# Sparse convolutional attention: sharing the copies of z between two engines, and other places for u, y and the feed-forward phases

## The chip, the cores and the metric

The kernel runs on 1 core of a Trainium2 chip, as one program. The metric is the device time of one execution in microseconds; less is better. Engines are named as in the profile: PE is TensorE (PEld its weight loads), DVE is VectorE, ACT is ScalarE, POOL is GpSimd, SP is SyncE.

## The reference, cut to what matters

Input x has 8 sequences of 512 tokens of 128 features, all fp32. Four layers follow each other, each added to x after a layer norm:

```python
x = x + attn_a(layernorm(x))   # sparse convolutional attention, 16 heads of 64
x = x + ffn(layernorm(x))      # routing to 64 slots, a gated update, attention among slots, back to tokens
x = x + attn_b(layernorm(x))   # causal attention with rotary positions, 16 heads of 64
x = x + ffn(layernorm(x))      # the same feed-forward again
```

The change lies in the first layer. There the 512 tokens are 32 rows of 16; a query sees its own row and the two rows before it, causally, and the first token (48 + 1 keys):

```python
sim  = einsum('bhnid,bhnjd->bhnij', q * 64**-0.5, k_windows)      # n: row, i: query in it, j: 49 keys
attn = softmax(masked sim)
attn = einsum('gh,bhnij->bgnij', w_th, attn)                       # heads mixed
out  = einsum('bhnij,bhnjd->bhnid', attn, v_windows) @ w_out + b_out
```

## The kernel before

The first part of the kernel, here called the convolution (lines 718 to 1387), folds the weights so that for each head the scores are a product of u and the normalised tokens, where u is the tokens times a folded query and key matrix, and the output is a sum over heads of z times a folded value and output matrix (cmat). So each batch (one sequence, `it` 0 to 7) needs: 16 products u, one for each head; scores; softmax; transposed probabilities (probT); z, tokens weighted by the probabilities, for each head; and y, the sum over the heads of z times cmat.

A batch is eight groups of four rows. The work of a batch runs in 12 steps (`STEPS`), and four engines run the same list of steps, each in its own queue in program order, tied by semaphores. In step s:

- TensorE (`step`, L1123): scores of group s (s < 8, 17 matmuls); y of the previous batch (s < 4, 32 matmuls; `pe_y`); in step 6 the next batch's token transposes, in steps 8 to 10 the next batch's u (`U_BESIDE`, three matmuls for each head, `pe_u`); four transposes of the probabilities of group s-3; z of group s-4 (`pe_z`, eight matmul instructions into two banks). After step 11 the next batch's windows are transposed (`pe_wt`, 16 transposes).
- VectorE (`step`, L1358): maxima and shift of group s, sums of group s-1, in step 4 the statistics of the next batch, in step 5 its normalisation, in step 6 its tokens out of the bank, then the copies of z of group s-4 out of the two banks (`keep_z`), then the residual addition of y.
- ScalarE (`batch`, L1189): the exponential of group s, in step 6 the next batch's tokens out of the bank, in steps 8 to 10 the copies of u (`keep_u`), then the copy of probT of group s-3 (`keep_probT`), and after step 11 half of the window copies (`keep_wt`; VectorE does the other half).
- GpSimd (`batch`, L1264): the division of group s-1 by its sums; after group 3 the next batch's norm and a bias; in step 8 the next batch's windows.

z and y go through a ring of two banks (`zring`), u, tokens and windows through another ring of two (`front`): TensorE may fill a bank again only when its copy is done. z of a group fills both banks, one for each half `bl` of the row pairs; z of the next group waits for both copies. z lies in SBUF as head by token, so a copy writes runs of 16 elements.

The feed-forward layer is cut into 24 phases for two batches together (`k`), numbered j, each with small pieces on some of the engines: `ffn_pe`, `ffn_act`, `ffn_pool` and `ffn_dve` (L454 to L705). Three of its first four calls run inside the convolution, spread over three batches from it = 2 on: 0 to 2 are the statistics and normalisation; 3 and 4 transposes of two halves of the tokens and their copies (ScalarE, VectorE); 5 a product and gelu; 6 logits and their eight largest; 7 replaces these; 8 subtracts the largest on GpSimd (L583) and takes exponentials on ScalarE (L545); 9 sums on VectorE and scales on GpSimd; 10 sums over tokens (L482); 11 and 12 a transpose and gates, 12 and 13 tanh on ScalarE; 14 to 21 new slots, their attention and output weights; 22 and 23 the output (L532). One bank serves all of them, one phase after the other (`fring`). `SIDE` says where a phase runs: key (batches since the call began, place), where place s is the end of step s and place s + 0.5 is inside it, for TensorE just behind y, for VectorE behind the sums and ahead of z, for ScalarE behind the exponential, for GpSimd behind the division. `PREP_AT` and `CAST_AT` do the same in batch 1 for preparations of weights.

After the last batch come y of batch 7 with the last phases, and from about 601 us on the rotary attention and the remaining feed-forward calls, which the change doesn't touch.

Of the kernel before, what the change touches and what calls it, by code (L numbers as in the profile page):

```python
# [80 lines left out]
def hybrid_block(nc, x_in, w_qkv, w_out, b_out, w_th, wqkv_b, wo_b, slot_init, w1, b1, w2, b2, tau, Wih, Whh,  # L81
# [64 lines left out]
    with ExitStack() as whole:  # L146
# [571 lines left out]
        with ExitStack() as ctx:  # L718
# [297 lines left out]
            def pe_y(pe, it, t):  # L1016
# [14 lines left out]
                if t % 2:  # L1031
# [5 lines left out]
            U_BESIDE = {GROUPS: range(0, 5), GROUPS + 1: range(5, 10), GROUPS + 2: range(10, H)}  # L1037
# [6 lines left out]
            SIDE = {(0, 8): 0, (0, 9): 1, (0, 10): 2, (1, 0): 3, (1, 1.5): 4, (1, 1): 5, (1, 2): 6, (1, 3): 7, (1, 4): 8,  # L1044
                    (1, 5): 9, (1, 6): 10, (1, 7): 11, (1, 8): 12, (1, 9): 13, (1, 10): 14, (1, 11): 15,
                    **{(2, s + (0.5 if m else 0)): 16 + 2 * s + 1 - m for s in range(TILES) for m in range(2)}}
# [10 lines left out]
            def run_batches(eng, begin, step, between, finish):  # L1057
# [11 lines left out]
                finish(B - 1)  # L1069

# [10 lines left out]
            with nc.Block() as block:  # L1081
# [23 lines left out]
                def _(pe):  # L1105
# [17 lines left out]
                    def step(it, s, before, more):  # L1123
                        if s < GROUPS:
                            pe_scores(pe, it, s)
                        if before is not None:
                            pe_y(pe, before, s)
# [7 lines left out]
                        if 0 <= s - Z_LAG < GROUPS:  # L1135
                            pe_z(pe, it, s - Z_LAG)
                        conv_side(pe, ffn_pe, prep_pe, it, s)
# [10 lines left out]
                def _(act):  # L1148
# [33 lines left out]

                    def keep_probT(it, g):

                        act.wait_ge(s_pt[g % 4], it * (GROUPS // 4) + g // 4 + 2)
                        nc.scalar.activation(probT[:, g % 2, :, :, :].rearrange("p a b c -> p (a b c)"),
                                             bank[TB][:, :], ACT.Copy).then_inc(s_ptk, 1)

                    def batch(it, more):  # L1189
                        for s in range(STEPS):  # L1190
# [11 lines left out]
                            if 0 <= s - PT_LAG < GROUPS:  # L1202
                                keep_probT(it, s - PT_LAG)
                            conv_side(act, ffn_act, lambda eng, j: None, it, s)
# [85 lines left out]
                def _(dve):  # L1290
# [43 lines left out]
                    def keep_z(it, g):  # L1334
                        tokens = z[:, :, 1 + GROUP * g * QROW:1 + GROUP * (g + 1) * QROW]\
                            .rearrange("p h (r b q) -> p r b h q", r=2, b=2)
                        for bl in range(2):
                            key = ("z", g, bl)
                            zring.wait_full(dve, key, it)
                            zring.free(nc.vector.tensor_copy(  # L1340
                                tokens[:, :, bl, :, :],
                                bank[ZB[zring.slot(key)]][:, :].rearrange("p (r h q) -> p r h q", r=2, q=QROW)), key)
# [622 lines left out]
```

How the kernel before makes its waits and increments, by code:

```python
    def wait_full(self, eng, key, it):  # L47
        s, nth = self.at[key]
        eng.wait_ge(self.full[s], it * self.per[s] + nth + 1)
# [6 lines left out]
    def wait_empty(self, eng, key, it):  # L56
        s, nth = self.at[key]
        eng.wait_ge(self.empty[s], it * self.per[s] + nth + 1)
# [1 line left out]
    def wait_freed(self, eng, key, it):  # L60
        s, nth = self.at[key]
        eng.wait_ge(self.empty[s], it * self.per[s] + nth + 2)
# [102 lines left out]
        def alone(eng, semaphore, count):  # L165
            if not isinstance(count, int):
                count = eng.to_reg(count)
            eng.wait_ge(s_x, 16)
            eng.wait_ge(semaphore, count)
# [31 lines left out]
            def pool_rstd(self, pool, call):  # L203
                n = self.n
                alone(pool, self.moments, call * n + n)
                _, moments, spread, rstd = self.bufs
                nc.gpsimd.tensor_scalar(spread[:, 0:n], moments[:, 0:n, 1], EPS, 1.0, ALU.add, ALU.mult)\
                    .then_inc(self.spread, 1)
                pool.wait_ge(self.spread, call + 1)
                nc.gpsimd.tensor_tensor(rstd[:, 0:n], spread[:, 0:n], power[:, 0:n], ALU.pow).then_inc(self.rstd, 1)
# [1 line left out]
            def pool_apply(self, pool, call, src, dst):  # L212
                _, moments, _, rstd = self.bufs
                pool.wait_ge(self.rstd, call + 1)
                for t in range(self.n):
                    ins = nc.gpsimd.tensor_scalar(dst(t), src(t), moments[:, t, 0:1], rstd[:, t:t + 1],
                                                  ALU.subtract, ALU.mult)
```

## Time and profile before

| | before |
|---|---|
| median of 3 runs, us | 1517.89 (1517.88 to 1518.11) |
| the profiled execution, us | 1518.67 |
| its span, us | 1516.9 |
| PE busy in the span | 1366.9 (90%) |
| DVE, ACT, POOL busy | 934.9 (62%), 772.3 (51%), 374.8 (25%) |
| mean granted TensorE clock | 0.956 |

The span is the time from the first to the last instruction; the execution's own time also holds what lies before and after it. Matmuls are pipelined and overlap in the records, so a PE that is busy all the time is not PE at its peak. An engine's line in a timeline ends, in brackets, with the time it sat idle just before and with what ended that. The clock is in parts of the full 2.4 GHz; the lower level is 0.5 (1.2 GHz), and a value between them is a mean over a stretch in which both were granted.

### The profile page before, as it was taken

The numbers are of one execution on the slowest core, as the hardware profiler recorded it, in microseconds if no ns is written. First come the engines' busy times: TensorE is split into PE (matmuls) and PEld (weight loads), VectorE is DVE, ScalarE is ACT, GpSimd is POOL, SyncE is SP. The second block draws the span as 40 slices with busy tenths as digits, with TensorE's granted clock in tenths as the row PEclk, the third lists the DMA queues.
The fourth block names the chain that finished last, engine by engine and source line by source line (L and its number), as shares of the span: only waits on it lengthen the run. The fifth ranks groups of instructions, "written<-read, shape, count | busy, mean of one in ns | idle before, by whom it ended". The sixth has DMA issues, their size and how long they took to land.

```text
span 1516.9 us, 27018 instructions
## 1 busy us (share of the span) xinstructions
PE 1366.9 (90%) x10138; PEld 1053.2 (69%) x10138; DVE 934.9 (62%) x2299; ACT 772.3 (51%) x2000; POOL 374.8 (25%) x402
## 2 busy tenths in 40 slices
PE   5998999899989997789999999999899999899974
PEld 4777778686868686567766766767667677667652
DVE  3346353635544564789677777776685786686633
ACT  3342433324241421477667476677576676676731
POOL 1113122203121320423222312332232232223000
PEclk8799999999999999799999999999999999999995
DMA  6510000000000000201101101111011011001000
GB/s 182 81 49 29 1 1 2 0 1 1 1 1 1 1 2 0 84 29 57 43 36 43 50 35 40 39 63 50 15 57 43 29 57 57 29 36 49 16 0 14
DMA packets 38480, 50.20 MB, mean 33 GB/s; under 512 B 7696, under 2 KB 19792, under 8 KB 37968
## 3 DMA queue, kind: packets, MB, share of 16 engines
q1 hardware_dynamic: 36736, 47.16, 9.5%
q8 instruction: 82, 1.34, 0.4%
q10 hardware_dynamic: 1616, 1.32, 0.3%
q14 instruction: 46, 0.38, 0.1%
HBM read 10.70 MB, written 4.19 MB: 10 GB/s over the span
## 4 chain that ended last, share of the span: by engine, by line
PE 33%; DVE 13%; ACT 9%; issue 3%; POOL 2%; DMA 0%; SPq 0%; DVEq 0%; POOLq 0%; PEldq 0%
PE bank L1643 7%; PE bank L1595 6%; PE bank L1625 6%; ACT r_prob L1709 4%; DVE r_ntop L1819 4%; PE bank L1669 4%; PE bank L1578 3%; PE bank L1574 2%; DVE r_by_cos L1810 2%; ACT r_probT L1725 1%; DVE r_kT L1801 1%; ACT r_straight L1700 1%; POOL r_crossed L1756 1%; DVE r_xn L224 1%; ACT r_ctxT L1720 1%
## 5 line engine op out<-in xcount | busy, mean ns | idle before, releaser
L1709 ACT ACTIVATE r_prob<-bank,r_ntop 128x512 f32<-128x512 f32 (+3 forms) x512 | 264.4, 526 | 260.7 <-DVE r_ntop L1819 259.2
L1819 DVE TENSOR_REDUCE r_ntop<-bank 128x1 f32<-128x512 f32 (+3 forms) x512 | 220.5, 482 | 55.6 <-PE bank L1603 54.7
L1756 POOL TENSOR_TENSOR r_crossed<-r_crossed,rope_sb 128x512 f32<-128x512 f32 x128 | 174.6, 1367 | 215.3 <-DMA r_crossed<-r_straight 215.0
L1595 PE MATMUL bank<-r_kT,r_qT 64*128 64x256 f32 (+1 forms) x1536 | 196.0, 374 | 29.5 <-ACT r_prob L1709 29.4
L1625 PE MATMUL bank<-ident,r_prob 128*128 128x128 f32 x1280 | 188.5, 283 | 9.2 <-DVE r_probT L1839 5.6
L1595 PEld LDWEIGHTS bank<-r_kT,r_qT 64*128 64x128 f32 x1536 | 128.3, 191 | 68.9 <-issue 62.3
L1625 PEld LDWEIGHTS bank<-ident,r_prob 128*128 128x128 f32 x1280 | 143.0, 142 | 41.8 <-issue 17.6
L1643 PE MATMUL bank<-r_probT,r_vals 128*64 128x512 f32 (+3 forms) x1024 | 151.7, 438 | 0.0
L1180 ACT ACTIVATE prob<-shifted 128x392 f32<-128x392 f32 x64 | 34.5, 539 | 209.8 <-DVE shifted L1325 209.8
L1340 DVE COPY z<-bank 128x512 f32<-128x512 f32 x128 | 81.4, 678 | 96.5 <-PE bank L1009 96.5
L1256 POOL TENSOR_TENSOR prob<-prob,inv 128x392 f32<-128x392 f32 x64 | 54.4, 850 | 348.8 <-DVE inv L1332 348.8
L981 PEld LDWEIGHTS bank<-win,u 128*128 128x128 f32 x1024 | 129.5, 200 | 0.6
L1643 PEld LDWEIGHTS bank<-r_probT,r_vals 128*64 128x64 f32 x1024 | 68.2, 136 | 88.8 <-issue 78.4
L981 PE MATMUL bank<-win,u 128*128 128x49 f32 x1024 | 126.6, 279 | 0.0
L1027 PE MATMUL bank<-cmat,z 128*128 128x128 f32 x1024 | 121.5, 277 | 0.0
L1810 DVE TENSOR_TENSOR r_by_cos<-r_straight,rope_sb 128x512 f32<-128x512 f32 x128 | 117.5, 918 | 3.1 <-ACT r_straight L1700 3.0
L1775 POOL TENSOR_SCALAR r_inv_wide<-r_inv 128x512 f32<-128x512 f32 x64 | 39.5, 617 | 315.4 <-DVE r_inv L1829 315.0
L1027 PEld LDWEIGHTS bank<-cmat,z 128*128 128x128 f32 x1024 | 117.0, 192 | 0.1
L1725 ACT ACTIVATE r_probT<-bank 128x512 f32<-128x512 f32 x192 | 108.3, 608 | 0.4 <-PE bank L1625 0.4
L1709 ACT ACTIVATION_READ_ACCUMULATOR r_prob<-bank,r_ntop 128x1 f32 x512 | 102.7, 201 | 0.0
L1168 ACT ACTIVATE u<-bank 128x512 f32<-128x512 f32 x128 | 76.1, 598 | 41.1 <-PE bank L953 35.8
L1853 DVE TENSOR_TENSOR r_ctxT<-bank,r_ctxT 128x512 f32<-128x512 f32 x64 | 43.9, 686 | 85.7 <-PE bank L1643 84.7
(245 smaller groups left out, 2366.0 us busy)
## 6 DMA issues: line engine op xcount, KB each, us to landing
r_crossed<-r_straight SPq DMA_DIRECT2D x256, 128.0 KB, 2.0
wqkv_sb<-in_L_attn_a_w_qkv_dram SPq DMA_DIRECT2D x1, 1536.0 KB, 7.8
wide<-in_L_attn_b_wqkv_dram SPq DMA_DIRECT2D x3, 512.0 KB, 3.5
out_dram<-x SPq DMA_DIRECT2D x6, 256.0 KB, 2.8
unmixed<-cmat SPq DMA_DIRECT2D x8, 128.0 KB, 3.1
wide<-unmixed SPq DMA_DIRECT2D x1, 1024.0 KB, 4.9
mixed<-wide SPq DMA_DIRECT2D x1, 1024.0 KB, 4.5
cmat<-mixed SPq DMA_DIRECT2D x8, 128.0 KB, 6.0
```

Of the source, the lines that this page charges most:

```text
L981: ins = nc.tensor.matmul(dst[:, s * KEYS:(s + 1) * KEYS], u[:, hf, r, :, :].rearrange("p h q -> p (h q)"), win[:, r, 0:KEYS], start=False, ...
L1027: ins = nc.tensor.matmul(dst[:, (t % 2) * D:(t % 2 + 1) * D], z[:, h, t * P:(t + 1) * P], cmat[:, h, :], start=(h == 0), stop=(h == H - 1 ...
L1168: front.free(nc.scalar.activation(u[:, h // HALF, :, h % HALF, :], by_row(bank[FB[front.slot(("u", h))]]), ACT.Copy), ("u", h))
L1340: zring.free(nc.vector.tensor_copy(tokens[:, :, bl, :, :], bank[ZB[zring.slot(key)]][:, :].rearrange("p (r h q) -> p r h q", r=2, q=QROW)) ...
L1595: nc.tensor.matmul(dst[e][:, at + lo:at + hi], qT[rows[e], p, t * P:(t + 1) * P], kT[rows[e], p, lo:hi], start=(at + lo == 0), stop=False, ...
L1625: ins = nc.tensor.transpose(PB[pring.slot(key)][:, at:at + P], prob[:, p % 2, e, OFF[t] + k * P:OFF[t] + (k + 1) * P], ident[:, :])
L1643: ins = nc.tensor.matmul(CB[0][e * DH:(e + 1) * DH, k * P:N], vals[:, k, h * DH:(h + 1) * DH], probT[:, p % 2, e, OFFT[k]:OFFT[k] + w], st ...
L1709: ins = nc.scalar.activation(prob[:, p % 2, e, OFF[t]:OFF[t] + w], SB[sring.slot((p, n, e))][:, at:at + w], ACT.Exp, bias=ntop[:, p % 2, e ...
L1725: ins = nc.scalar.activation(probT[:, p % 2, e, OFFT[k]:OFFT[k] + 512], PB[pring.slot(key)][:, :], ACT.Copy)
L1756: nc.gpsimd.tensor_tensor(crossed[:, g % C, :], crossed[:, g % C, :], rope_sb[:, 1, :], ALU.mult)\
L1810: nc.vector.tensor_tensor(by_cos[:, g % Y, :], straight[:, g % A, :], rope_sb[:, 0, :], ALU.mult)\
L1819: ins = nc.vector.tensor_reduce(ntop[:, p % 2, e, t:t + 1], SB[sring.slot((p, n, e))][:, at:at + w], AX_X, ALU.max, negate=True)
```

## The change

Four edits, all in the convolution's order of work; every matmul, copy and addition stays, with the same operands.

1. The two copies of z of a group: the half `bl` = 0 stays on VectorE, `bl` = 1 goes to ScalarE, behind its copy of probT.
2. u of the next batch: 2, 6 and 8 heads in steps 8, 9 and 10 instead of 5, 5 and 6 (`U_BESIDE`, for TensorE and ScalarE).
3. In TensorE's step, y of the previous batch goes from behind the scores to behind z, that is behind the phase at place s + 0.5, and in step 3 behind the transposes of group 0.
4. Other places for the feed-forward phases (`SIDE`, for four engines): 0 to 2 move from the ends of steps 8, 9, 10 into them; 3 from the end of step 0 to step 11 of the batch before; 4 and 5 from step 1 to step 0; 6 and 7 from the ends of steps 2 and 3 into steps 1 and 2; 8 from the end of step 4 to the end of step 2; 9 from the end of step 5 into step 3; 10 from the end of step 6 to the end of step 4; 11 from 7 to 6; 12 from 8 to 9; 13 from the end of step 9 into step 10. 14 to 23 keep their places.

```diff
-            U_BESIDE = {GROUPS: range(0, 5), GROUPS + 1: range(5, 10), GROUPS + 2: range(10, H)}
+            U_BESIDE = {GROUPS + 0: range(0, 2), GROUPS + 1: range(2, 8), GROUPS + 2: range(8, 16)}
...
-            SIDE = {(0, 8): 0, (0, 9): 1, (0, 10): 2, (1, 0): 3, (1, 1.5): 4, (1, 1): 5, (1, 2): 6, (1, 3): 7, (1, 4): 8,
-                    (1, 5): 9, (1, 6): 10, (1, 7): 11, (1, 8): 12, (1, 9): 13, (1, 10): 14, (1, 11): 15,
-                    **{(2, s + (0.5 if m else 0)): 16 + 2 * s + 1 - m for s in range(TILES) for m in range(2)}}
+            SIDE = {(0, 8.5): 0, (0, 9.5): 1, (0, 10.5): 2, (0, 11.5): 3, (1, 0.5): 4, (1, 0): 5, (1, 1.5): 6, (1, 2.5): 7,
+                    (1, 2): 8, (1, 3.5): 9, (1, 4): 10, (1, 6): 11, (1, 9): 12, (1, 10.5): 13, (1, 10): 14, (1, 11): 15,
+                    (2, 0.5): 16, (2, 0): 17, (2, 1.5): 18, (2, 1): 19, (2, 2.5): 20, (2, 2): 21, (2, 3.5): 22, (2, 3): 23}
...
+            def tokens(g, bl):
+                return z[:, :, 1 + GROUP * g * QROW:1 + GROUP * (g + 1) * QROW]\
+                    .rearrange("p h (r b q) -> p r b h q", r=2, b=2)[:, :, bl, :, :]
+
+            def z_bank(key):
+                return bank[ZB[zring.slot(key)]][:, :].rearrange("p (r h q) -> p r h q", r=2, q=QROW)
...
                     def step(it, s, before, more):
                         if s < GROUPS:
                             pe_scores(pe, it, s)
-                        if before is not None:
-                            pe_y(pe, before, s)
                         conv_side(pe, ffn_pe, prep_pe, it, s + 0.5)
...
                         if 0 <= s - Z_LAG < GROUPS:
                             pe_z(pe, it, s - Z_LAG)
+                        if before is not None:
+                            pe_y(pe, before, s)
                         conv_side(pe, ffn_pe, prep_pe, it, s)
...
+                    def keep_z(it, g):
+                        key = ("z", g, 1)
+                        zring.wait_full(act, key, it)
+                        zring.free(nc.scalar.activation(tokens(g, 1), z_bank(key), ACT.Copy), key)
...
                             if 0 <= s - PT_LAG < GROUPS:
                                 keep_probT(it, s - PT_LAG)
+                            if 0 <= s - Z_LAG < GROUPS:
+                                keep_z(it, s - Z_LAG)
                             conv_side(act, ffn_act, lambda eng, j: None, it, s)
...
                     def keep_z(it, g):
-                        tokens = z[:, :, 1 + GROUP * g * QROW:1 + GROUP * (g + 1) * QROW]\
-                            .rearrange("p h (r b q) -> p r b h q", r=2, b=2)
-                        for bl in range(2):
-                            key = ("z", g, bl)
-                            zring.wait_full(dve, key, it)
-                            zring.free(nc.vector.tensor_copy(
-                                tokens[:, :, bl, :, :],
-                                bank[ZB[zring.slot(key)]][:, :].rearrange("p (r h q) -> p r h q", r=2, q=QROW)), key)
+                        key = ("z", g, 0)
+                        zring.wait_full(dve, key, it)
+                        zring.free(nc.vector.tensor_copy(tokens(g, 0), z_bank(key)), key)
```

## Rows read from the trace of the kernel before

**Rows 1.** Busy time (instructions) by engine after the convolution, clock, DMA share, GB/s.
```profile
601.00:1517.00 916.00, 829.49 (x6345) 607.31 (x6344) 638.15 (x1513) 574.41 (x1624) 240.74 (x233) 0.95 0.11 40
```

**Rows 2.** The same view: PE, PEld, DVE, ACT, POOL busy, PEclk; batches 1 to 5, 7.
```profile
107.41:177.38 69.97, 63.81 (x458) 53.26 (x456) 36.54 (x92) 24.71 (x44) 18.68 (x17) 0.95 0.05 16
...
177.38:200.14 22.76, 22.76 (x205) 22.71 (x203) 7.71 (x17) 2.16 (x4) 2.55 (x3) 1.00 0.01 1
200.14:217.05 16.91, 15.03 (x122) 12.56 (x119) 13.39 (x36) 4.79 (x12) 5.03 (x6) 1.00 0.00 1
217.05:239.98 22.93, 21.20 (x110) 14.12 (x109) 10.23 (x32) 13.13 (x24) 11.53 (x15) 1.00 0.00 1
239.98:266.47 26.49, 25.70 (x224) 24.62 (x222) 10.19 (x27) 6.13 (x9) 2.55 (x3) 1.00 0.01 1
266.47:288.25 21.78, 18.15 (x140) 15.17 (x138) 17.54 (x59) 6.15 (x14) 7.90 (x8) 0.92 0.00 1
288.25:313.94 25.69, 22.91 (x125) 15.73 (x124) 9.88 (x22) 14.00 (x29) 3.44 (x5) 1.00 0.00 0
...
313.94:382.05 68.11, 62.50 (x452) 51.84 (x449) 35.22 (x94) 21.66 (x46) 19.84 (x26) 1.00 0.00 1
382.05:456.91 74.86, 67.67 (x486) 56.24 (x483) 37.70 (x106) 26.29 (x50) 13.90 (x16) 0.95 0.00 1
...
525.01:582.30 57.29, 50.83 (x422) 44.40 (x419) 36.49 (x103) 15.42 (x28) 10.90 (x12) 1.00 0.01 2
```

**Rows 3.** Who waited for whom: TensorE, 52.73 to 582.30; total, times, longest.
```profile
PE bank L1009 <- DVE z L1340: 17.6, 25, 1.5
PE bank L994 <- ACT probT L1186: 12.9, 9, 3.4
PE bank L953 <- ACT u L1168: 3.2, 4, 1.2
PE bank L514 <- ACT sc_exp L566: 2.8, 2, 1.4
PE bank L468 <- DVE wide L608: 2.4, 3, 0.8
...
PE bank L526 <- ACT ynT L574: 0.7, 2, 0.4
...
PE bank L532 <- DVE x L703: 0.7, 2, 0.3
```

**Rows 4.** The page's costliest groups: the copies of z and of u.
```profile
L1340 DVE COPY z<-bank 128x512 f32<-128x512 f32 x128 | 81.4, 678 | 96.5 <-PE bank L1009 96.5
...
L1168 ACT ACTIVATE u<-bank 128x512 f32<-128x512 f32 x128 | 76.1, 598 | 41.1 <-PE bank L953 35.8
```

**Rows 5.** Batch 2 in order of time: start, duration, instruction, idle before.
```profile
205.23 1.26 DVE L1340 COPY z<-bank 128x512 f32<-128x512 f32 x2
...
206.64 1.13 PE L1009 MATMUL bank<-probT,winT 64*128 64x256 f32 x8 [0.48 <-DVE z L1340]
...
215.99 1.13 PE L1009 MATMUL bank<-probT,winT 64*128 64x256 f32 x8 [0.91 <-DVE z L1340]
...
218.71 0.50 PE L953 MATMUL bank<-xqT_high,amat_high 128*128 128x512 f32 x1
...
219.52 0.39 PE L953 MATMUL bank<-xqT_high,amat_high 128*128 128x512 f32 x1
...
236.41 1.13 PE L1009 MATMUL bank<-probT,winT 64*128 64x256 f32 x8 [1.47 <-DVE z L1340]
```

**Rows 6.** The same view of batch 3.
```profile
277.59 1.06 ACT L545 ACTIVATE wide<-wide 128x1024 f32<-128x1024 f32 x1 [6.73 <-POOL wide L583]
...
279.69 0.63 PE L994 MATMUL bank<-ident,prob 128*128 128x128 f32 x4 [3.14 <-ACT probT L1186]
...
303.39 0.50 PE L953 MATMUL bank<-xqT_high,amat_high 128*128 128x512 f32 x1 [1.23 <-ACT u L1168]
```

**Rows 7.** The same view: GpSimd's normalisation for the feed-forward, in batch 2.
```profile
232.60 6.23 POOL L216 TENSOR_SCALAR rows<-x,fn_moments,fn_rstd 128x128 f32<-128x128 f32 x8
```

## The prediction, made before the change was run

> **What bounds the kernel now.** I read the engines' busy shares, then the windows, then who waited for whom, then the order of time around each long wait. The change touches only the convolution; what comes after it, 916 us from 601 on, runs the same instructions [rows 1], so I cost the convolution alone, 52.73 to 582.30, eight batches, 0 to 7. There TensorE is busy for 51 to 68 us of the 57 to 75 that a batch takes (batches 1 to 7 [rows 2]): it is the bound, and what can be won is its waits and the stretches at the lower clock level. Batch 2 has little feed-forward work and takes 62.60 us in three stages: steps 0 to 3, 22.76 (TensorE busy throughout), steps 4 to 7, 16.91 (1.88 idle), steps 8 to 11 with the next batch's window transposes, 22.93 (1.73 idle). Batch 3, with feed-forward phases 3 to 15, takes 26.49, 21.78 and 25.69; in its middle stage 3.63 us are idle and the clock is 0.92 on average. Batch 5 is batch 3 again with a mean clock of 0.95; batch 4 (phases 16 to 23 and 0 to 2) takes 68.11 [rows 2], and batch 6 repeats batch 4.
>
> The waits of TensorE by their releasers [rows 3]: 17.6 us for VectorE's copy of z (25 times), 12.9 for ScalarE's copy of the transposed probabilities (9 times), 3.2 for u copies, 2.8, 2.4, 0.7 and 0.7 for feed-forward steps. About 40 us in all; the lower clock after the longest ones adds a few.
>
> **Part 1, z copies shared.** Removed from VectorE: 64 copies at 678 ns; added to ScalarE: 64 copies from a PSUM bank, of the same size, scattered in runs of 16 as the u copies are, whose row gives 598 ns [rows 4]. TensorE's product z(g+1) needs both copies of z(g). Today they follow each other, so it waits 1.26 us and more after VectorE gets to them; afterwards each engine does one.
> - Step 5: z(1) waits 0.48 [rows 5] since VectorE comes to z(0) at 205.23, after the statistics. ScalarE would be at its half a microsecond earlier, VectorE would end at about 205.9: the 0.48 goes. But the next transpose (step 6) hangs on the chain statistics, normalisation, shift, exponential, ScalarE's copy, which no part of this shortens, so most of it is given back; I keep 0.1.
> - Step 7: z(3) waits 0.91 [rows 5]. One copy less is 0.6 to 0.7; with the earlier shift, 0.9 gained.
> - Step 11: z(7) has only z(6) ahead of it and waits 1.47 [rows 5]. With one copy and its semaphores 0.80 stays: 0.67 gained.
> What ScalarE's new wait holds up: behind it on ScalarE's queue stand the u copies (steps 8 to 10), the exponential of the next step and, in step 11, the first window copy. TensorE fills the next u bank for 0.8 us after z (a head begins at 218.71, the next at 219.52 [rows 5]), and the copy takes 0.6, so I cost this at nothing; if that cover is gone it is 0.6 us in each of three steps of seven batches, 12.6 us.
> The bounds of one copy on ScalarE, from the rows next to it: 0.598 (u) and 0.678 (as slow as on VectorE); I take 0.598, the same engine and pattern. Between them lie 0.08 us, at three places of eight batches 2 us.
> The Trainium skill, "ScalarE: Activation LUTs", Rules for kernel authors, budgets about 0.3 us for an activation and 0.83 ns for each element. An estimate from it for 512 elements is 0.72 us, against the 0.598 of the row; with it the time would come out some 3 us higher, near 1488. The row decides.
>
> **Part 2, u as 2, 6, 8 heads instead of 5, 5, 6.** The same 48 products and 16 copies. The two-bank ring costs a wait after each pair inside a group and none at its end, where transposes and z give ScalarE time: six such waits now, five then, 0.25 us. The windows copy on GpSimd and the normalisations stand ahead of step 9 by several microseconds either way.
>
> **Part 3, y last in its group.** In steps 0 to 2 this changes the order against feed-forward phases only; in step 3 the first transpose goes ahead of y(3), so its copy is ready sooner. No wait stands there today: nothing by itself.
>
> **Part 4, places of the phases.** TensorE's work on them is unchanged; what matters is what lies between a phase and the next that needs its result.
> - Phases 4 and 5 were neighbours, and 5 waited 0.8 [rows 3]. Now y(0), over 3 us, lies between: 0.8 gained in batches 3, 5, 7. Phase 3 goes to step 11 of the batch before, ahead of z(7), into the 0.80 that stays there: its 0.4 comes free.
> - Phases 8 to 10 stood in steps 4 to 6. There ScalarE sits for 6.73 us at its exponential, until GpSimd's subtraction ends; the step's own exponential and the probability copy queue behind, and TensorE waits 3.14 [rows 6]. In steps 0 to 3 a step lasts 5.7 us (a quarter of 22.76) because of y, in steps 4 to 7 4.2 (of 16.91). I walked it: logits at the start of step 1, maxima done before step 2, replacement by 5.7 us into step 2, subtraction by 7.7, exponential by 8.8, sums' weights on VectorE and GpSimd by 12.3, and TensorE's sums at the end of step 4, about 15. Step 3's exponential is held up by 0.1, which its transposes three steps later don't feel. So the middle stage loses its long wait and its low clock and gains 1.6 us of TensorE work in step 4 that covers VectorE's normalisation. I get 17.0 for the stage against 21.78 [rows 2]: 4.8.
> - Phases 12 and 13 delay the u copies by 0.4 and 1.23 (the second in [rows 6]); now they follow each other ahead of eight heads and cost about 1.15: 0.45 gained.
> - In batches 4 and 6, phases 16 and 17, 20 and 21, 22 and 23 were neighbours: 1.4, 0.35 and 0.35 each time [rows 3]. Half of a pair now stands ahead of y: 2.1 a batch.
>
> **The sum**, gains in us. Batch 0: 0.9 (step 7), 0.1, 0.67, 0.25, about 2.0. Batch 1, whose preparation phases stay where they are and keep the 3.4 us wait (the longest of the 12.9 [rows 3]): 2.3 (the z copies ahead of them on VectorE, one window copy). Batch 2: 2.0. Batch 3: 1.1 (stage one, with phase 3), 4.8, 1.0 (z(7) 0.3 beyond what phase 14 hides, 0.45, 0.25), 6.9. Batch 4: 2.0 + 2.1 = 4.1. Batch 5: as 3, with more of the low clock, 7.8. Batch 6: 4.1. Batch 7, no u to hide anything: 1.1, 1.6, 1.3, about 4.0. Together 33.2. The profiled execution took 1518.67 (span 1516.9 and 1.8 around it): 1485.5. It is 0.78 above the median of the runs shown, so 1485 (1484.7) in those terms.
>
> **Rivals.**
> 1. The feed-forward chain only moves its wait: ScalarE held at the subtraction in step 2, GpSimd late with a normalisation, and TensorE stops one step later. For it: the chain of some ten microseconds on four in-order queues is as long as before. Against: y fills the steps so that TensorE needs none of the chain for two of them, 11 us. Then only parts 1 and 2 count, about 16 us: 1502. Chance 0.10. A variant: phase 3 in step 11 waits for GpSimd, which needs 6.23 us for the rows' normalisation [rows 7]; ended at 238.83 today, it would be 4 us too late there if its statistics were not also moved up. I see it done 4 us ahead of need; each microsecond missed costs 3 in all.
> 2. ScalarE comes late to its half of z, behind exponentials and u copies, and TensorE waits for it as it did for the second copy on VectorE: the z part of all batches is lost and with it the cover in steps 8 to 10, some 12 us: 1497. For it: 3.2 us of waits for u already show that ScalarE paces steps 8 to 10 [rows 3]. Chance 0.11.
> 3. Slower: the clock falls in steps 8 to 10. After the 3.14 us wait it was below full for part of a stage (0.92 [rows 2]). If the sharper ping-pong of eight heads lowered it, TensorE's 21.20 us of work in the last stage would run at half level (1.2 GHz); half of that stage at it costs 10.6 us, in seven batches 74: 1485 + 74 = 1559. It decides once over 4.7 us a batch are lost. Against: with waits of 1.47 and a ring that pauses after every pair, the clock of that stage is 1.00 [rows 2]. Chance 0.03. The Trainium skill, "TensorE: Matmul & The Clock Gate", A second HAM failure mode: psum-queue depth-cycling, tells of just this, small idle times between groups of products that cycle through banks and a clock that swings; this trace does not agree.
>
> **How the numbers follow.** Forecast case 0.70 (1479 to 1491); better, where batch 1 also keeps its clock and step 6 gains too, 0.05 (1476); rival 1 0.10, rival 2 0.11, rival 3 0.03, nothing measurable 0.01. The range of 8 in 10 is 1478 to 1499: it takes in rival 2 and the 2 us of the copy, and leaves out rivals 1 and 3 and the best case. A change of 0.2% is about what a measurement can tell from none: faster 0.95, same 0.01, slower 0.04 (rival 3, and 0.01 taken from rival 1 for its variant at its worst).
>
> **What would show it.** VectorE's z copies 64 instead of 128, as many on ScalarE at about 0.6 us; waits of TensorE for VectorE's z below 5 us in all and for ScalarE's below 10; batch 2 near 60.6, batch 3 near 67, batch 4 near 64; no wait of 3.14 in batches 3 and 5 and a clock of 1.00 there; phase 3's transposes straight after z(6). Wrong if batches 3 and 5 stay above 71, if a wait for GpSimd's rows stands in step 11, or if steps 8 to 11 of batch 2 get longer than 22.9. All of it fails if the time after 601 changes by more than a microsecond.

## The result, and the profile after

The changed kernel takes **1474.17 us** (median of four runs, 1471.41 to 1478.58) against 1517.89 before: a ratio of 0.9715, 95% interval 0.9691 to 0.9739. The profiled execution took 1474.11 with a span of 1472.3; TensorE is busy for 1348.9 us of it (92%), VectorE 891.5 (61%), ScalarE 806.1 (55%), and the mean granted clock is 0.965. The forecast was 1485, in a range from 1478 to 1499: faster, as said, but 3.8 us below the range.

First the windows of after by batch and stage, cut as in [rows 1, 2] (columns: stretch, length, busy PE, PEld, DVE, ACT, POOL, PEclk, DMA share, GB/s): batch 1; batch 2 in three stages; batch 3 in three stages; batches 4, 5 and 7; everything behind.

```profile
98.39:165.78 67.39, 64.32 (x459) 53.72 (x457) 30.37 (x84) 29.07 (x52) 18.65 (x17) 0.95 0.05 16
165.78:188.48 22.70, 22.70 (x204) 22.66 (x202) 7.53 (x16) 2.66 (x6) 2.55 (x3) 1.00 0.01 1
188.48:204.16 15.68, 14.73 (x123) 12.34 (x120) 11.72 (x33) 5.68 (x14) 5.04 (x6) 1.00 0.01 2
204.16:226.05 21.89, 21.40 (x115) 14.52 (x114) 7.28 (x27) 16.29 (x30) 11.57 (x15) 1.00 0.00 1
226.05:251.15 25.10, 25.10 (x220) 24.14 (x218) 12.92 (x45) 7.11 (x10) 5.17 (x5) 1.00 0.01 2
251.15:267.30 16.15, 16.15 (x139) 13.79 (x137) 12.43 (x37) 5.62 (x13) 5.72 (x7) 1.00 0.00 1
267.30:291.82 24.52, 22.83 (x126) 15.87 (x125) 7.44 (x18) 17.41 (x34) 3.46 (x5) 1.00 0.00 1
291.82:354.80 62.98, 61.64 (x455) 51.90 (x453) 30.22 (x86) 25.96 (x55) 19.91 (x26) 1.00 0.00 1
354.80:420.58 65.78, 64.10 (x482) 53.81 (x480) 32.79 (x98) 30.24 (x57) 14.35 (x16) 1.00 0.00 1
...
483.55:536.36 52.81, 49.70 (x418) 43.63 (x415) 31.19 (x95) 19.26 (x35) 11.34 (x12) 1.00 0.00 1
536.36:1472.30 935.94, 846.48 (x6493) 623.45 (x6489) 639.62 (x1526) 576.20 (x1630) 242.17 (x235) 0.95 0.11 39
```

In batch 3's middle stage, 21.78 us with 3.63 idle and a clock of 0.92 before, TensorE has work for all of its 16.15 us at full clock. The batches, from the first score product of one to that of the next, in us:

| | b0 | b1 | b2 | b3 | b4 | b5 | b6 | b7 | sum |
|---|---|---|---|---|---|---|---|---|---|
| before | 54.68 | 69.97 | 62.60 | 73.96 | 68.11 | 74.86 | 68.10 | 57.29 | 529.57 |
| after | 45.48 | 67.39 | 60.27 | 65.77 | 62.98 | 65.78 | 62.97 | 52.81 | 483.45 |
| gained | 9.20 | 2.58 | 2.33 | 8.19 | 5.13 | 9.08 | 5.13 | 4.48 | 46.12 |
| forecast | 2.0 | 2.3 | 2.0 | 6.9 | 4.1 | 7.8 | 4.1 | 4.0 | 33.2 |

What follows batch 7 took 934.6 us before and 935.9 after, and what precedes batch 0 grew by 0.2: 46.1 - 1.3 - 0.2 is the 44.6 between the spans. Two things stand out: batch 0 gained 7 us more than the sum gave it, and every other batch 0.3 to 1.3 more.

The waits of TensorE in the convolution of after (total, times, longest), beside [rows 3]:

```profile
PE bank L994 <- ACT probT L1200: 4.8, 7, 1.1
PE bank L1009 <- DVE z L1353: 3.3, 11, 0.8
PE bank L953 <- ACT u L1177: 2.8, 3, 1.1
PE bank L963 <- ACT winT L1183: 1.9, 7, 0.3
PE bank L509 <- DVE val L670: 1.0, 1, 1.0
PE bank L1009 <- ACT z L1195: 0.9, 1, 0.9
```

17.6 us for z have become 3.3 for VectorE's half and 0.9 for ScalarE's; 12.9 for probT are 4.8; those for sc_exp, wide (L608), ynT and x are gone. The copies themselves, by line in the same stretch (the last number of each line is idle time ahead of them), beside [rows 4]:

```profile
L1177 ACT ACTIVATE u<-bank 128x512 f32<-128x512 f32 x112 | 66.0, 598 | 22.4 <-PE bank L953 17.7
...
L1353 DVE COPY z<-bank 128x512 f32<-128x512 f32 x64 | 43.0, 672 | 106.4 <-PE bank L1009 106.4
...
L1195 ACT ACTIVATE z<-bank 128x512 f32<-128x512 f32 x64 | 39.1, 611 | 17.0 <-PE bank L1009 17.0
```

64 on each engine; ScalarE's takes 0.611 us, and the forecast took the 0.598 of u. Step 11 of batch 2 in order of time (start, duration, instruction, idle before), beside the last line of [rows 5]:

```profile
221.71 0.66 PE L463 MATMUL bank<-ident,rows 128*128 128x128 f32 x4
222.61 1.13 PE L1009 MATMUL bank<-probT,winT 64*128 64x256 f32 x8 [0.24 <-DVE z L1353]
...
221.81 0.69 DVE L1353 COPY z<-bank 128x512 f32<-128x512 f32 x1 [7.38 <-PE bank L1009]
...
221.85 0.61 ACT L1195 ACTIVATE z<-bank 128x512 f32<-128x512 f32 x1 [0.45 <-PE bank L1009]
```

The two copies run side by side, phase 3's transposes (L463) lie in what is left of the wait, and 1.47 has become 0.24. And phase 8 with its surroundings in batch 3, beside [rows 6]:

```profile
245.62 1.91 POOL L583 TENSOR_TENSOR wide<-wide,best 128x1024 f32<-128x1024 f32 x1 [1.02 <-DVE wide L620]
...
247.57 1.06 ACT L545 ACTIVATE wide<-wide 128x1024 f32<-128x1024 f32 x1 [4.03 <-POOL wide L583]
248.53 0.53 ACT L1189 ACTIVATE prob<-shifted 128x392 f32<-128x392 f32 x1
...
247.12 0.62 PE L994 MATMUL bank<-ident,prob 128*128 128x128 f32 x4
247.58 3.74 PE L1027 MATMUL bank<-cmat,z 128*128 128x128 f32 x32
```

Step 2 begins at 239.71 (226.05 and two steps of 7.24 and 6.42). The subtraction ends 7.8 us into it and the exponential 8.9, where the walk had 7.7 and 8.8, and meanwhile TensorE has y (L1027) to do.

### The profile page after: what moved, and what is told of

It is laid out like the page before. It is cut to its first block, busy times and chain, and to the rows that moved or that the text cites. A ratio compares the mean times of both kernels' runs of the same rounds, so it can differ in the third digit from the quotient of the medians.

```text
span 1472.3 us, 27018 instructions
## 1 busy us (share of the span) xinstructions
PE 1348.9 (92%) x10138; PEld 1040.3 (71%) x10138; DVE 891.5 (61%) x2235; ACT 806.1 (55%) x2064; POOL 377.0 (26%) x402
## 4 chain that ended last, share of the span: by engine, by line
PE 34%; DVE 13%; ACT 10%; issue 3%; POOL 2%; DMA 0%; SPq 0%; DVEq 0%; POOLq 0%; PEldq 0%
PE bank L1654 7%; PE bank L1606 7%; PE bank L1636 6%; ACT r_prob L1720 5%; DVE r_ntop L1830 4%; PE bank L1680 4%; PE bank L1589 4%; PE bank L1585 2%; DVE r_by_cos L1821 1%; ACT r_probT L1736 1%; DVE r_kT L1812 1%; ACT r_straight L1711 1%; POOL r_crossed L1767 1%; DVE r_xn L224 1%; ACT r_ctxT L1731 1%
## 5 line engine op out<-in xcount | busy, mean ns | idle before, releaser
L981 PEld LDWEIGHTS bank<-win,u 128*128 128x128 f32 x1024 | 123.0, 192 | 0.6
L981 PE MATMUL bank<-win,u 128*128 128x49 f32 x1024 | 120.4, 271 | 0.0
L1027 PE MATMUL bank<-cmat,z 128*128 128x128 f32 x1024 | 120.4, 276 | 0.0
L1027 PEld LDWEIGHTS bank<-cmat,z 128*128 128x128 f32 x1024 | 117.0, 192 | 0.3
L1821 DVE TENSOR_TENSOR r_by_cos<-r_straight,rope_sb 128x512 f32<-128x512 f32 x128 | 114.2, 892 | 2.8 <-ACT r_straight L1711 2.8
L1353 DVE COPY z<-bank 128x512 f32<-128x512 f32 x64 | 43.0, 672 | 106.4 <-PE bank L1009 106.4
```

The costliest lines, as they stand in the source:

```text
L981: ins = nc.tensor.matmul(dst[:, s * KEYS:(s + 1) * KEYS], u[:, hf, r, :, :].rearrange("p h q -> p (h q)"), win[:, r, 0:KEYS], start=False, ...
L1027: ins = nc.tensor.matmul(dst[:, (t % 2) * D:(t % 2 + 1) * D], z[:, h, t * P:(t + 1) * P], cmat[:, h, :], start=(h == 0), stop=(h == H - 1 ...
L1821: nc.vector.tensor_tensor(by_cos[:, g % Y, :], straight[:, g % A, :], rope_sb[:, 0, :], ALU.mult)\
```

## The experiments

Twelve runs, in three sets, each on a chip of its own. All times are medians beside runs of the kernel before on the same chip, whose medians were 1517.38, 1523.83 and 1518.19. One thing blurs them: executions of one and the same kernel differ by up to 13 us, and the mean granted clock goes with the time. In the third set the kernel before took 1511.76 at a mean clock of 0.962 and 1524.24 at 0.953. By an estimate from these two clocks the longer run spent some 27 us more at the lower level, where half the work gets done, which is about 13 us. What is to be told apart is therefore read from the lengths of stages in the profiles, which repeat to 0.1 us wherever the clock is 1.00.

**The kernels before and after, again.** No edit.

> The kernel before, once more, for its profile. If chance sets the clock in batch 0 between 55 and 72 us, each batch from 1 on repeats its length to a few tenths of a microsecond, and batch 0 takes either 54.7 us or, with the full clock, about 47.5 (8.0 for its first four steps, as in the changed kernel's profile, instead of 13.2, and 2 in the steps after). If the kernel before always has the lower clock there and only some part of the change removes it: 54.7.

> The changed kernel once more, five rounds. By chance in batch 0: times in two bunches about 8 us apart, 1471 to 1474 and 1479 to 1482, and a profile with batch 0 at 45.5 or about 53; batches 1 to 7 repeat to a few tenths. If the change sets the clock there: batch 0 at 45.5 again and no second bunch.

Before: 1523.2, a single run. After: 1474.14 (1470.19 to 1482.83, six runs), ratio 0.9698, 0.966 to 0.9736. By themselves the two settle nothing: batch 0 took 54.56 and 45.49 again, as if the change set the clock. And one expectation missed: batch 2 of before_again took 65.10 instead of 62.60, at a clock of 0.93 in its middle and 0.91 in its last stage. Now the window from 55 to 72 us, in batch 0, columns as above. The kernel before:

```profile
55.00:72.00 17.00, 17.00 (x83) 16.32 (x81) 8.55 (x21) 3.68 (x8) 2.84 (x4) 0.50 0.90 105
```
The kernel after:
```profile
55.00:72.00 17.00, 16.57 (x142) 14.97 (x142) 14.27 (x38) 5.77 (x12) 6.74 (x8) 1.00 0.92 106
```
no_side, below, which in batch 0 has the instructions of after:
```profile
55.00:72.00 17.00, 17.00 (x87) 16.43 (x88) 8.28 (x19) 3.24 (x8) 2.54 (x3) 0.53 0.91 113
```
cast_later, below, which in batch 0 has those of before:
```profile
55.00:72.00 17.00, 16.65 (x142) 15.15 (x141) 14.43 (x38) 4.76 (x10) 6.74 (x8) 1.00 0.86 111
```

The profiled execution of before ran these 17 us at the lower level and did 83 products; after, it is 142 at the full one. But cast_later has the full clock there, and no_side the lower one; before_again shows 0.54, and the other nine profiles 1.00. So either level occurs with either kernel's instructions, and the change does not set it. The lower one stands in two of the five profiles with the batch 0 of before and in one of five with that of after; whether the change makes it rarer is open. With the full clock throughout and the instructions of before, batch 0 takes 47.71 us (only_side, below; 47.76 in side_y), so 7.0 of the 9.2 us are the clock's and 2.2 the change's, against 2.0 forecast; with the instructions of after the two levels lie 7.1 apart (52.58 in no_side, 45.48 in after). How much of the scatter of the run times comes from this stretch was not shown, since only profiled executions tell their clock by stage.

**Taking one part out of after.** no_z: both copies on VectorE again. no_u: 5, 5 and 6 heads. no_y: y behind the scores. no_side: the old places of the phases.

```diff
-                            if 0 <= s - Z_LAG < GROUPS:
-                                keep_z(it, s - Z_LAG)
...
-                        key = ("z", g, 0)
-                        zring.wait_full(dve, key, it)
-                        zring.free(nc.vector.tensor_copy(tokens(g, 0), z_bank(key)), key)
+                        for bl in range(2):
+                            key = ("z", g, bl)
+                            zring.wait_full(dve, key, it)
+                            zring.free(nc.vector.tensor_copy(tokens(g, bl), z_bank(key)), key)
```
```diff
-            U_BESIDE = {GROUPS + 0: range(0, 2), GROUPS + 1: range(2, 8), GROUPS + 2: range(8, 16)}
+            U_BESIDE = {GROUPS: range(0, 5), GROUPS + 1: range(5, 10), GROUPS + 2: range(10, H)}
```
```diff
+                        if before is not None:
+                            pe_y(pe, before, s)
                         conv_side(pe, ffn_pe, prep_pe, it, s + 0.5)
...
-                        if before is not None:
-                            pe_y(pe, before, s)
                         conv_side(pe, ffn_pe, prep_pe, it, s)
```
```diff
-            SIDE = {(0, 8.5): 0, (0, 9.5): 1, (0, 10.5): 2, (0, 11.5): 3, (1, 0.5): 4, (1, 0): 5, (1, 1.5): 6, (1, 2.5): 7,
+            SIDE = {(0, 8): 0, (0, 9): 1, (0, 10): 2, (1, 0): 3, (1, 1.5): 4, (1, 1): 5, (1, 2): 6, (1, 3): 7, (1, 4): 8,
...
```

> The changed kernel with both z copies back on VectorE; u, y and the places of the phases as changed. My theory: the z part is worth about 1.6 us a batch (step 5 0.1, step 7 0.9, step 11 0.67), some 12 us in all, so about 1486. If ScalarE's copy had brought nothing (rival 2): 1474 to 1476. The clock of batch 0 between 55 and 72 us: if chance gives it, any of the two levels can be seen there, with the same instructions; if the change gives it, it tells whether the z part does (half level here, then 7 us more, about 1493).

> The changed kernel with u as 5, 5 and 6 heads again. My theory: one wait of the two-bank ring less in each of seven batches, 0.25 us each, and in step 11 nothing: 2 us slower, 1476. A rival, that the even groups are also what keeps ScalarE's z copies off the u copies, gives 0.6 us in each of three steps of seven batches, some 12 us: 1486.

> The changed kernel with y right behind the scores again, phases in their new places. My theory: phases 4 and 5, 16 and 17, 20 and 21, 22 and 23 are neighbours again: 0.8 us in three batches, 2.1 in two, and 3 loses nothing: some 6.6 us slower, 1481. Rival: y's place matters for itself, through the earlier transposes of group 0, about 0.5 us more in each batch: 1485. If neither, 1474.

> The changed kernel with the feed-forward phases in their old places. My theory: phases 8 to 10 stop TensorE again in batches 3, 5 and 7 (4.8, 4.8 and 1.6 us, the lower clock after it in batch 5 1 more), 12 and 13 cost 0.45 twice, phase 3 0.4 three times; the neighbours 16 to 23 stay apart thanks to y: some 14 us slower, 1488. Rival 1 (the chain only moved its wait): no slower than 1476.

**Putting parts into before.** only_z: the shared copies alone (first diff, with VectorE's `keep_z` as in the change). only_side: the new places alone (second diff). side_y: the new places, and y last (second and third).

```diff
+                            if 0 <= s - Z_LAG < GROUPS:
+                                keep_z(it, s - Z_LAG)
```
```diff
-            SIDE = {(0, 8): 0, (0, 9): 1, (0, 10): 2, (1, 0): 3, (1, 1.5): 4, (1, 1): 5, (1, 2): 6, (1, 3): 7, (1, 4): 8,
+            SIDE = {(0, 8.5): 0, (0, 9.5): 1, (0, 10.5): 2, (0, 11.5): 3, (1, 0.5): 4, (1, 0): 5, (1, 1.5): 6, (1, 2.5): 7,
...
```
```diff
-                        if before is not None:
-                            pe_y(pe, before, s)
                         conv_side(pe, ffn_pe, prep_pe, it, s + 0.5)
...
+                        if before is not None:
+                            pe_y(pe, before, s)
                         conv_side(pe, ffn_pe, prep_pe, it, s)
```

> The kernel before with nothing but one z copy of each group moved to ScalarE. From the chip runs so far (middle stage 1.23 and last stage 0.77 us a batch where nothing else stops TensorE): batches 2, 4 and 6 2.0 us shorter, 3, 5 and 7 0.5 to 1.5 because their feed-forward wait stands over it; 12 us in all, 1505 at the clock of the profile of before. My prediction had 1.6 a batch. Rival 2 (ScalarE comes late): 1517.

> The kernel before with the new places of the feed-forward phases alone (copies of z, groups of u and the place of y as before). Theory, that these places take the long wait out of the middle stage whatever else is done, but need y behind the products to part the neighbouring phases in steps 0 to 3: batches 3 and 5 get a middle stage of about 17.0 us (21.57 and 22.47 before), batch 7 gains some 3 us, the first stage of batches 4 and 6 stays near 28.4, batch 2 stays near 62.6; together about 15 to 17 us and 1501 to 1503. Rival A, that places, z and y work only together (ScalarE and VectorE too late in step 4 without the shared copies): the middle stage of batch 3 stays over 19 and the time over 1508. Rival B, that the places carry more than the sum gave them, also in batches 4 and 6: below 1497.

> The kernel before with the new places of the phases and y last in its group; copies of z and groups of u as before. Theory, by the stages of the kernel without the z part: batches 3 and 5 at 67.9 us (the u part takes 0.26), batches 4 and 6 at 65.2 (first stage 25.56 instead of 28.36), batch 2 at 62.5, and a time of 1492 to 1497 where batch 0 runs at the full clock level, some 8 us more where it does not. Rival, that the u part carries weight of its own without shared copies of z: last stage of batch 2 at 22.9 is as before, but batches 3 and 5 at 69 and more.

Times, and lengths from the profiles, in us (middle: from step 4 to the first product of u in step 8, last: from there to the next batch; [rows 2] cut batch 3 0.21 later there, so 21.78 and 25.69 are 21.57 and 25.90 here):

| | median (range) | ratio, interval | b2 middle, last | b3 first, middle, last | b4 first | b7 |
|---|---|---|---|---|---|---|
| before | 1517.89 | 1 | 16.92, 22.92 | 26.49, 21.57, 25.90 | 28.36 | 57.29 |
| only_side | 1504.2 (1504.03-1504.42) | 0.9906 [0.9871, 0.9941] | 16.92, 22.93 | 26.06, 16.98, 25.87 | 28.36 | 54.68 |
| side_y | 1491.49 (1488.12-1495.82) | 0.9824 [0.9784, 0.9864] | 16.91, 22.93 | 25.10, 16.98, 25.87 | 25.55 | 53.73 |
| no_u (side, y, z) | 1482.47 (1478.01-1485.85) | 0.977 [0.9733, 0.9807] | 15.68, 22.60 | 25.11, 16.14, 25.41 | 25.56 | 52.81 |
| after | 1474.17 (1471.41-1478.58) | 0.9715 [0.9691, 0.9739] | 15.68, 21.89 | 25.10, 16.15, 24.52 | 25.56 | 52.81 |
| only_z | 1507.16 (1506.59-1513.24) | 0.9908 [0.9877, 0.9938] | 15.67, 22.56 | 26.49, 21.52, 24.54 | 31.61 | 56.63 |
| no_z | 1494.45 (1489.91-1498.96) | 0.986 [0.9814, 0.9906] | 16.91, 22.66 | 25.11, 16.98, 25.53 | 25.56 | 53.74 |
| no_y | 1485.59 (1479.99-1492.71) | 0.9795 [0.975, 0.9839] | 15.68, 21.89 | 26.05, 16.15, 24.53 | 28.36 | 53.75 |
| no_side | 1492.41 (1488.09-1499.14) | 0.9841 [0.9797, 0.9886] | 15.68, 21.89 | 25.55, 22.53, 24.06 | 25.56 | 57.10 |

What follows:
- **The places** take the long wait out of batch 3's middle stage whatever stands beside them: 21.57 to 16.98 in only_side, and it returns without them (22.53 in no_side, with a wait of 3.8 and a clock of 0.85). Rival 1 is out.
- **y last** is worth nothing for batch 2, but 0.95 in batch 3 (26.05 to 25.10) and 2.8 in batch 4 (28.36 to 25.56), and the new places alone leave batch 4's first stage as it was. In no_y batch 2 loses only 0.05, so its rival, y's place worth half a microsecond in each batch, is out.
- **z** gains 1.61 in batch 2 on top of before (only_z: 1.25 in the middle, 0.36 in the last stage). **u** gains 0.26 in batch 2 where z is not shared (22.92 to 22.66 in no_z). Together they gain 2.27 (side_y to after), 0.4 more than the two alone; in batches 3 to 5 it is 0.5 to 0.6 more (batch 3: z 1.29 and u 0.33 from side_y, both 2.18). In no_u most of the reason stands in the rows, which are from step 8 of batch 2:

```profile
204.38 0.60 ACT L1195 ACTIVATE z<-bank 128x512 f32<-128x512 f32 x1
204.87 1.08 ACT L1177 ACTIVATE u<-bank 128x512 f32<-128x512 f32 x2
...
205.51 0.51 PE L953 MATMUL bank<-xqT_high,amat_high 128*128 128x512 f32 x1 [0.44 <-ACT u L1177]
```

ScalarE's copy of z stands ahead of the first u copies, and TensorE, which needs their bank for the third head, waits 0.44. With two heads in step 8 it goes on to the transposes instead, and that wait is absent.

Against what was expected: by their times no_z (1494.45 against 1486), no_u (1482.47 against 1476) and no_y (1485.59 against 1481) came out slower than their theories. By the stages, putting the copies of z back costs 1.8 to 2.1 in each of the batches 2 to 6 (1.6 expected), the old groups of u 0.7 to 0.9 (0.25 expected; the rival there had the right cause, but in three steps, where the rows show a wait in one). The old places cost 17.9 in batches 3, 5 and 7 together (14 expected), part of it the lower clock. In only_z the middle stage gained as expected, but the last only 0.36 instead of 0.77.

only_z has one more number to explain: batch 4's first stage took 31.61. The windows of batch 4's steps 0 and 1 in only_z:

```profile
301.11:308.82 7.71, 6.33 (x58) 6.07 (x56) 2.49 (x6) 1.54 (x6) 0.00 (x0) 1.00 0.01 2
308.82:317.93 9.11, 9.11 (x53) 9.10 (x52) 1.80 (x4) 0.82 (x2) 0.85 (x1) 0.63 0.01 2
```
The second of them in before:
```profile
321.66:327.52 5.86, 5.86 (x54) 5.85 (x53) 1.80 (x4) 0.82 (x2) 0.85 (x1) 1.00 0.02 4
```

Behind the same wait of 1.38 us for the phases' exponential the clock fell here in the next step, which took 3.25 us longer, and did not in before. In only_z it fell in batch 6 too, in only_side in batch 6 (9.10) and not in batch 4 (5.86). The change takes this wait away, and in the eight profiles of kernels without it the step takes 5.81 or 5.82 in both batches.

**Batch 1's middle stage.** It went from 22.72 to 19.51, more than z gained elsewhere. In before, VectorE's copy L389, within SBUF, took 2.27 us, and ended with GpSimd's subtraction L1276. Here the two in the timeline of before:

```profile
143.51 2.27 DVE L389 COPY wide<-cols 128x128 f32<-128x128 f32 x1
...
143.07 2.63 POOL L1276 TENSOR_TENSOR wqkv_low<-wide,wqkv_high 128x1024 fp32r<-128x1024 f32 x1 [0.67 <-ACT wqkv_high L1211]
```
The same two in after, where the copy comes first:
```profile
133.25 0.23 DVE L389 COPY wide<-cols 128x128 f32<-128x128 f32 x1
...
133.91 2.64 POOL L1292 TENSOR_TENSOR wqkv_low<-wide,wqkv_high 128x1024 fp32r<-128x1024 f32 x1 [1.17 <-ACT wqkv_high L1227]
```

cast_later moves the subtraction (and ScalarE's cast) one step on, in the kernel before:

```diff
-            CAST_AT = {(1, 1): 0, (1, 5): 1, (1, 9): 2}
+            CAST_AT = {(1, 1): 0, (1, 6): 1, (1, 9): 2}
```

> The kernel before with one edit: the second preparation of the wide weights (ScalarE's cast and GpSimd's subtraction of 2.63 us in batch 1) moves from step 5 to step 6. Theory, that VectorE's copy of the columns (128x128 within SBUF) took 2.27 us instead of 0.23 because it waited for GpSimd's subtraction to end, and that TensorE's wait of 3.44 us in step 7 of batch 1 came from there: the copy takes 0.2 to 0.3 us, the wait falls to 1.4 or less, and batch 1's middle stage goes from 22.72 to about 20.7. Rival A, that the copy is slow by itself or by something else: it still takes over 2 us and the stage stays at 22.7. Rival B, that the collision only moves to the next copy within SBUF (VectorE's subtraction for the low part of the window's transposes, 0.69 us): that one takes over 2 us and the stage gains less than 1. The time as a whole changes by 2 us at most, below what one look can tell.

The two in its timeline:

```profile
138.50 0.23 DVE L389 COPY wide<-cols 128x128 f32<-128x128 f32 x1
...
143.38 2.63 POOL L1276 TENSOR_TENSOR wqkv_low<-wide,wqkv_high 128x1024 fp32r<-128x1024 f32 x1 [1.83 <-ACT wqkv_high L1211]
```
And of its waits of TensorE from 110 to 160 us the first:
```profile
PE bank L994 <- ACT probT L1186: 2.0, 2, 1.4
```

The copy takes 0.23, TensorE's longest wait for probT falls from 3.4 to 1.4, and the stage from 22.72 to 20.67, as the first theory said. Rivals A and B are out: the low part of the window's transposes behind it takes 0.69. That moving ScalarE's cast did it is out too: in before the cast ended at 143.00, 4 us ahead of the exponential that was late, and in only_z, with the cast in its old place, the copy takes 0.23 and the wait is 1.04. The time, 1514.88 (1511.58 to 1520.63; ratio 0.9991, 0.9967 to 1.0014), can't show 2 us. So 2.05 of the 3.2 us are this collision, which the change removed by accident: with copies of z less ahead of it VectorE reaches L389 before GpSimd begins (only_z by itself has the stage at 19.49, no_z at 22.72). This stage does not run at the full clock (0.88 before, 0.92 in cast_later), but before's instructions take 22.72 at 0.92 too, in only_side.

**A better version.** In better, ScalarE copies probT ahead of the exponential in steps 3 to 7, and phases 12 and 13 go to the ends of steps 8 and 9, ahead of the heads of u in the next step. phases_12_13 has the second edit alone, the first of these two diffs.

```diff
-                    (1, 2): 8, (1, 3.5): 9, (1, 4): 10, (1, 6): 11, (1, 9): 12, (1, 10.5): 13, (1, 10): 14, (1, 11): 15,
+                    (1, 2): 8, (1, 3.5): 9, (1, 4): 10, (1, 6): 11, (1, 8): 12, (1, 9): 13, (1, 10): 14, (1, 11): 15,
```
```diff
+                            if 0 <= s - PT_LAG and s < GROUPS:
+                                keep_probT(it, s - PT_LAG)
...
-                            if 0 <= s - PT_LAG < GROUPS:
+                            if GROUPS <= s < GROUPS + PT_LAG:
```

> The changed kernel with two more edits: ScalarE copies the transposed probabilities ahead of the step's exponential while scores run (steps 3 to 7), and phases 12 and 13 stand at the ends of steps 8 and 9. The 0.6 us wait of TensorE in step 6 (for that copy, queued behind an exponential that waits for VectorE) goes in seven batches, the 1.14 us wait for u in step 10 of batches 3 and 5 falls to 0.4 or less: 5 to 6 us, about 1469 at the same clock. Rival: the chain behind the exponential is what decides in steps 6 and 7, and z waits instead: same time, 1474.

> The kernel after with phases 12 and 13 one step earlier (ahead of the products of steps 8 and 9), the second of the two edits of the version that took 1471.13; ScalarE's copy of the probabilities stays behind the exponential. Theory, that this edit alone carries the gain of that version, because it takes the phases away from the eight heads of u in step 9: last stage of batches 3 and 5 at 24.1 (24.52 after), batch 7 at 51.7 (52.81 after), batch 2 at 60.27 as after; together 2 us, 1472. Rival, that the earlier copy of the probabilities is what shortens these stages: batch 3's last stage stays at 24.5, batch 7 at 52.8, the time at 1474.

better: 1471.13 (1470.4 to 1478.4; ratio 0.9672, 0.9642 to 0.9701), 3 us below after in the same set, though the intervals overlap. It was expected 5 to 6 below. phases_12_13: 1476.0 (1472.41 to 1478.98; ratio 0.9719, 0.9678 to 0.976), which its times don't tell from after; two of its four runs are near 1479. Its stages do: batch 3's last stage 24.06 (24.52 after, 24.11 better), batch 7 52.02 (52.81 after, 51.65 better), batch 2 60.29. The longest wait for u in batch 3, in step 10, in the timeline of after:

```profile
280.26 0.50 PE L953 MATMUL bank<-xqT_high,amat_high 128*128 128x512 f32 x1 [1.14 <-ACT u L1177]
```
And the longest in that of phases_12_13:
```profile
279.75 0.50 PE L953 MATMUL bank<-xqT_high,amat_high 128*128 128x512 f32 x1 [0.62 <-ACT u L1177]
```

In after, ScalarE has the two tanh of phases 12 and 13, each with a wait of 0.7 for VectorE, right ahead of the first u copies of step 10. So the old places of 12 and 13 were the better ones, by 0.46 and 0.44 in batches 3 and 5 and 0.8 in batch 7, 1.7 us in all; the earlier copy of probT adds 0.4 in batch 7 alone. For that copy the rival of better holds: in batch 2 step 6 falls from 4.84 to 4.45, but z waits 0.64 for the copy in step 7, and the middle stage stays at 15.68.

## Why the prediction was wrong, and where it was right

The working explains the direction and most of the size: like for like (batch 0 at one clock) the convolution gained 2.2 + 2.6 + 2.3 + 8.2 + 5.1 + 9.1 + 5.1 + 4.5 = 39.1 us against 33.2. The time fell out of the range because two errors added up. Either alone, with the 1.5 us lost ahead and behind, would have left it inside: 33.2 and the clock's 7.0 make 1480, 39.1 without the clock 1481.

- **The base, the first step that failed.** The sum starts from "The profiled execution took 1518.67", one execution, with batch 0 at the lower clock for 17 us. No row of the clock in the prediction covers batch 0, yet the page's line of the clock, a digit in tenths for each 37.9 us, has a 7 in second place:

```profile
PEclk8799999999999999799999999999999999999995
```

  7.0 us lay there, and the sum had nothing for them. The change does not set this level, so that the execution after had the full clock there is put down to chance.
- **Parts 1 and 2, the second step that failed, and the mis-sized term.** By itself each came out near its size in batch 2: z 1.61 (1.67 forecast), u 0.26 (0.25, a figure that no row gave). For z that is luck in part, as two errors cancel: 1.25 in the middle stage (1.0 forecast) and 0.36 in the last (0.67). The step that failed is adding them as independent. ScalarE's copy of z was costed "at nothing" in steps 8 to 10 because TensorE has 0.8 us to do; with five heads in step 8 that cover is missing, 0.44, and the new groups restore it. Together 2.27 in batch 2. And in batches 3 and 5, where the term missed most, I gave z and u only 0.55 (0.3 and 0.25), holding that phase 14 and the emptied stages hide the rest; measured, side_y to after, 2.2 in each (67.95 to 65.77, 67.93 to 65.78; in batch 3 z alone 1.29, u alone 0.33, 0.56 more by the pair), of which in batch 3 0.83 lies in the middle stage, which I left at its 17.0 (16.98 without z, 16.15 with).
- **Part 3, "nothing by itself".** Right for batch 2 (62.60 to 62.54, by side_y). The pairs 16 and 17 to 22 and 23, costed at 2.1, gave 2.8 by the new order.
- **Part 4.** The middle stage came as walked where the places stand alone: 16.98, 4.6 gained in batch 3 against 4.8; the walk was meant for the whole change, which brought it to 16.15. Phase 3's rows were ready at 217.20, 4.5 us ahead of its transposes at 221.71; 4 were forecast. The item on phases 12 and 13 has the wrong sign: 0.45 gained was forecast, 0.46 lost is measured. The forecast cost of about 1.15 for the two together is the wait of 1.14 that stands there; what they would cost in the old places was read from the old order of u and z, and with the new one it is only 0.62.
- **Batch 1.** 2.3 forecast, 2.6 in the profile, by other steps than the ones named: "keep the 3.4 us wait" failed, it is 1.1 now, since it was a collision of VectorE with GpSimd (2.05 us) and not the chain of preparations. That the sum of the batch came close is luck. What hid this in the batch's length is its clock: its last stage is 25.17 in the profile of after, at 0.94, 24.42 in that of after_again, at 0.97, and 24.50 before, at 0.98.
- **Rivals.** Rival 2 would have shown as 10 us and more of waits for ScalarE's z: 0.9. Rival 3 asked for a lower clock in steps 8 to 11: it is 1.00 in batch 2's and batch 3's last stages, before and after. Where it is lower, it is so under either grouping of u (0.91 in batch 2 of before_again, 0.97 in batch 4 of better). The Trainium skill, "TensorE: Matmul & The Clock Gate", A second HAM failure mode: psum-queue depth-cycling, tells of a clock that swings over such ping-pong; in these stages of before and after the trace shows none.
- **The price of ScalarE's copy.** 0.611 measured, between the bounds 0.598 and 0.678. The Trainium skill, "ScalarE: Activation LUTs", Rules for kernel authors, gave an estimate of 0.72; its rule is for an activation whose bias is a pointer operand, which these copies do not have, and the row of u was the better guide.
- **A check that was too narrow.** "All of it fails if the time after 601 changes by more than a microsecond": behind batch 7 it changed by 1.3, with the same instructions. Over the fourteen profiles this stretch takes 933.1 to 936.6 us, whatever the kernel, so the check was made finer than its scatter.

## What to carry to other kernels

Before a sum is made against one profiled execution, read the granted clock of every stretch, also of those that the change hardly touches, and look for a second execution: here a stretch of 17 us at the lower level was worth 7 us. When two edits meet on one in-order queue (here copies of z and groups of u on ScalarE), cost the pair, by walking the queue once with both, and walk the old places of everything else again under the new order. A wait whose releaser took ten times as long as its size asks for is worth a look at what ran beside it, before it is booked to the chain.

## What the runs showed of the hardware

- VectorE's copy within SBUF waited while GpSimd subtracted SBUF operands: 2.27 us instead of 0.23 beside a subtraction of 2.63, ending 0.08 behind it. In after a VectorE subtraction of two SBUF operands was caught by a division:

```profile
136.53 1.37 DVE L1326 TENSOR_TENSOR xqT_low<-xkT,xqT_high 128x512 fp32r<-128x512 f32 x1 [0.86 <-ACT xqT_high L1169]
...
136.51 0.84 POOL L1272 TENSOR_TENSOR prob<-prob,inv 128x392 f32<-128x392 f32 x1
...
134.59 0.55 DVE L1346 TENSOR_REDUCE total<-prob 128x8 f32<-128x392 f32 x1
```

  1.37 instead of 0.69, while the sum over prob, in the middle of GpSimd's subtraction (133.91 to 136.55), took its usual 0.55. The Trainium skill, "SBUF — State Buffer", Who interferes with whom, says that VectorE and GpSimd share a pair of ports with an exclusive lock: a copy can enter a mode that takes the pair, an operation on two tensors in SBUF reads through it, and a reduction on this chip never contends. The trace agrees with each of the three: 2.27, 1.37 and 0.55.
- The granted clock of the same instructions differs between executions: 0.50 to 0.54 in three profiles and 1.00 in eleven from 55 to 72 us, in batch 0, with TensorE busy throughout where it was low (in before it was busy, at 1.00, from 52.73 to 55 too), and 0.63 or 1.00 behind the same 1.38 us wait in batch 4. What decides it in a given execution was not settled.
